# Layer 0 of a conditional residual stack as four concurrent 32-row products, in lanes staggered by three slots

## What was changed

Layer 0 is computed with 32-row products as well. The input is laid out on the host so that a partition block holds one time phase of all channels, and the layer's matrix is copied by DMA into each quadrant (`a0_rep`), as is done for the last layers. Layer 0 and the last layers share four banks (`aux_ps`), one per lane. Each of four lanes runs through all batches: layer 0 of the next batch (12 slots), 18 slots of convolution, the last layers of the batch before (12 slots), 18 slots of convolution; lane g starts 3g slots late. In the first stage all mixtures come before layer 0 of batch 0. Changes of names and of buffer places alone are left out below.

```diff
+CONV_A = 18
+LAG = 3
...
-        x_sb = two("x_sb", [P, PH, T])
+        x_sb = two("x_sb", [P, G, T])
...
-        a0_hi = two("a0_hi", [P, P], F32R)
-        a0_lo = two("a0_lo", [P, P], F32R)
+        a0_hi = two("a0_hi", [P, G, P], F32R)
+        a0_lo = two("a0_lo", [P, G, P], F32R)
         m_hi = two("m_hi", [P, G, P], F32R)
         m_lo = two("m_lo", [P, G, P], F32R)
+        a0_rep = sb("a0_rep", [P, 2, PAIR, G, P])
...
-        l0_ps = banks("l0_ps", 2)
-        y_ps = banks("y_ps", 2)
+        aux_ps = banks("aux_ps", G)
...
-            def replicate(pair, phases):
-
-                if pair >= B // PAIR:
-                    return
-                sp.wait_ge(m_out, pair + 1)
-                wait(sp, m_split, 2 * PAIR * (pair - 1))
+            def replicate(src, dst, loaded, pair, phases):
+
                 for p in phases:
                     for g in range(G):
-                        sp.dma_start(m_rep[rows(p), pair % 2, :, g, :],
-                                     m_all[rows(g), PAIR * pair:PAIR * (pair + 1), :]).then_inc(
-                                         rep_loaded[pair % 2], DMA)
+                        sp.dma_start(dst[rows(p), pair % 2, :, g, :],
+                                     src[rows(g), PAIR * pair:PAIR * (pair + 1), :]).then_inc(loaded[pair % 2], DMA)
+
+            def replicate_a0(pair, phases):
+                if pair < B // PAIR:
+                    wait(sp, a0_split, 2 * PAIR * (pair - 1))
+                    replicate(a0_all, a0_rep, a0_rep_loaded, pair, phases)
+
+            def replicate_m(pair, phases):
+                if pair < B // PAIR:
+                    sp.wait_ge(m_out, pair + 1)
+                    wait(sp, m_split, 2 * PAIR * (pair - 1))
+                    replicate(m_all, m_rep, m_rep_loaded, pair, phases)
...
+            sp.wait_ge(mix_out, NOG)
+            replicate_a0(0, range(PH))
+            replicate_a0(1, range(PH))
             load(2)
             sp.wait_ge(e_made, 1)
             sp.wait_ge(bias_out, 2)
-            replicate(0, range(PH))
+            replicate_m(0, range(PH))
+            load(3)
             for n in range(B + 2):
-                if n + 3 < B:
-                    load(n + 3)
-                pair, part = (n + 2) // 2, range(PER * (n % 2), PER * (n % 2 + 1))
-                replicate(pair, part[:1])
-                if 0 <= n - 2:
-                    store(n - 2, 1)
-                replicate(pair, part[1:])
+                part = range(PER * (n % 2), PER * (n % 2 + 1))
+                replicate_a0(n // 2 + 2, part)
+                replicate_m(n // 2 + 1, part)
+                if n + 4 < B:
+                    load(n + 4)
                 if 0 <= n - 1 < B:
                     store(n - 1, 0)
+                    store(n - 1, 1)
...
-            def layer0(n, h):
-
-                if n == 0 and h == 0:
+            def layer0_steps(n, p):
+
+                if n == 0 and p == 0:
                     pe.wait_ge(att_split, 4)
-                    pe.wait_ge(att3_ready, 1)
                     pe.wait_ge(att_t_ready, 1)
+                    pe.wait_ge(e_out, 1)
                 pe.wait_ge(a0_split, 2 * (n + 1))
-                pe.wait_ge(x_lo_done, HALVES * n + h + 1)
-                for k in range(PER):
-                    q = PER * h + k
-                    wait(pe, x1_lo_done, PH * n + q - 1)
-                    for i, (w, a) in enumerate(((a0_hi, x_hi), (a0_lo, x_hi), (a0_hi, x_lo))):
-                        mm = pe.matmul(l0_ps[:, k, :], w[n % 2][:], a[h][:, k, :], start=(i == 0), stop=(i == 2))
-                    mm.then_inc(l0_done, 1)
+
+                wait(pe, y_out, PH * (n - 3) + p + 1)
+                i, steps = 0, 3 * G
+                for g in range(G):
+                    h = g // PER
+                    if g % PER == 0:
+                        pe.wait_ge(x_lo_done, HALVES * n + h + 1)
+                    for w, a in ((a0_hi, x_hi), (a0_lo, x_hi), (a0_hi, x_lo)):
+                        mm = pe.matmul(aux_ps[:, p, :], w[n % 2][rows(p), g, :], a[h][rows(p), g % PER, :],
+                                       start=(i == 0), stop=(i == steps - 1))
+                        i += 1
+                        if i == steps:
+                            mm.then_inc(l0_done, 1)
+                        yield
...
             def out_steps(n, p):
                 pe.wait_ge(m_split, 2 * (n + 1))
                 pe.wait_ge(x2_lo_done, PH * (n + 1))
-                if n < B - 1 or p < PER:
-                    wait(pe, y_out, PH * n + p - 1)
+
+                if n + 2 < B:
+                    pe.wait_ge(x1_lo_done, PH * (n + 2) + p + 1)
+                else:
+                    pe.wait_ge(y_out, PH * (n - 1) + p + 1)
                 i, steps = 0, 3 * G
                 for g in range(G):
                     for w, a in ((m_hi, x2_hi), (m_lo, x2_hi), (m_hi, x2_lo)):
-                        mm = pe.matmul(out_bank(n, p), w[n % 2][rows(p), g, :], a[n % 2][rows(p), g, :],
+                        mm = pe.matmul(aux_ps[:, p, :], w[n % 2][rows(p), g, :], a[n % 2][rows(p), g, :],
                                        start=(i == 0), stop=(i == steps - 1))
                         i += 1
                         if i == steps:
                             mm.then_inc(y_done, 1)
                         yield
-            def lane(n, g):
-
-
-                if g >= PER and 0 <= n - 2 < B - 1:
-                    yield from out_steps(n - 2, g)
-                if n < B:
-                    yield from conv_steps(n, g)
-                if g < PER and 0 <= n - 1 < B - 1 or n == B + 1:
-                    yield from out_steps(min(n, B) - 1, g)
-
-            def turn(n):
-                quads = [lane(n, g) for g in range(G)]
-                slot, busy = 0, True
-                while busy:
-                    busy = sum([next(q, True) is None for q in quads]) > 0
-                    slot += 1
-                    if slot == 3 * G and n + 1 < B:
-                        layer0(n + 1, 1)
+            def lane(g):
+
+                for _ in range(LAG * g):
+                    yield
+                for n in range(B):
+                    if n + 1 < B:
+                        yield from layer0_steps(n + 1, g)
+                    conv = conv_steps(n, g)
+                    if 0 < n < B - 1:
+                        yield from itertools.islice(conv, CONV_A)
+                        yield from out_steps(n - 1, g)
+                    yield from conv
+                yield from out_steps(B - 2, g)
+                yield from out_steps(B - 1, g)
+
+            def in_turn(quads):
+
+                while sum([next(q, True) is None for q in quads]):
+                    pass
...
-            for i, (n, h, mixes) in enumerate(PARTS):
-                layer0(n, h)
-                if i == 1:
+            for m in range(EARLY_MIXES, MIXES):
+                if m == BIAS_MIXES:
                     bias_e()
-                for m in mixes:
-                    mixture(m)
+                mixture(m)
+            in_turn([layer0_steps(0, p) for p in range(PH)])
             for m in range(B // PAIR):
                 pair_product(m)
-            for n in range(B + 2):
-                turn(n)
-                if n + 2 < B:
-                    layer0(n + 2, 0)
+            in_turn([lane(g) for g in range(G)])
...
             act.wait_ge(e_out, 1)
-            for n in range(B + 2):
-                if 0 <= n - 2:
-                    evacuate_y(n - 2, 1)
+            for n in range(B + 1):
+                if 0 < n:
+                    x2_out(n - 1)
                 if n + 1 < B:
-                    x1_out(n + 1, 1)
-                if n < B:
-                    x2_out(n, range(0, PER))
-                if 0 <= n - 1 < B:
-                    evacuate_y(n - 1, 0)
-                if n < B:
-                    x2_out(n, range(PER, G))
-                if n + 2 < B:
-                    x1_out(n + 2, 0)
+                    x1_out(n + 1)
+                if 0 < n < B - 1:
+                    evacuate_y(n - 1)
+            evacuate_y(B - 2)
+            evacuate_y(B - 1)
...
             def split_a0(n):
-
+                pair = n // PAIR
+                src = a0_rep[:, pair % 2, n % PAIR]
+                pool.wait_ge(a0_rep_loaded[pair % 2], DMA * REP_DMAS * (pair // 2 + 1))
                 wait(pool, l0_done, PH * (n - 1))
-                nc.gpsimd.tensor_copy(a0_hi[n % 2][:], a0_all[:, n, :]).then_inc(a0_split, 1)
+                nc.gpsimd.tensor_copy(a0_hi[n % 2][:], src).then_inc(a0_split, 1)
                 pool.wait_ge(a0_split, 2 * n + 1)
-                nc.gpsimd.tensor_tensor(a0_lo[n % 2][:], a0_all[:, n, :], a0_hi[n % 2][:].bitcast(F32),
+                nc.gpsimd.tensor_tensor(a0_lo[n % 2][:], src, a0_hi[n % 2][:].bitcast(F32),
                                         ALU.subtract).then_inc(a0_split, 1)
...
-                wait(dve, l0_done, PH * (n - 1) + PER * (h + 1))
```

(100 more changed lines are left out.)

## What the kernel has to compute

```python
# x [32, 128, 2048], cond_128 [32, 128]; four residual layers, all in float32
def cond_mix(x, embedding, W0, b0, W1, b1, W2, b2, weight, bias_k):        # layers 0, 2, 3
    h = gelu(embedding @ W0 + b0); h = gelu(h @ W1 + b1)
    att = softmax(h @ W2 + b2)                                            # [32, 8]
    agg_w = einsum('bk,koi->boi', att, weight[..., 0])                    # a 128x128 matrix per batch
    return einsum('boi,bih->boh', agg_w, x) + (att @ bias_k)[:, :, None]

def grouped_conv(x, c, weight, c_weight, bias):                           # layer 1: 9 taps, 4 groups of 32
    out = conv_general_dilated(x, weight, (1,), [(4, 4)], feature_group_count=4)
    return out + (c @ c_weight.T)[:, :, None] + bias[None, :, None]

x = x + cond_mix(x, cond_128, *L0)
x = x + grouped_conv(x, cond_128, *L1)
x = x + cond_mix(x, cond_128, *L2)
x = x + cond_mix(x, cond_128, *L3)
```

## Where the time went without the edit

| what | value |
|---|---|
| median of three runs | 548.3 us |
| the profiled execution, its span | 546.15 us, 544.0 us |
| PE, PEld busy | 522.5 us (96%), 414.9 us (76%) |
| DVE, ACT, POOL busy | 320.6, 251.0, 105.2 us |
| chain that ended last, by line | cv_ps L379 49%, y_ps L399 20%, l_ps L364 17% |
| from one m_hi cast (POOL L575) to the next, steady part | 14.76 us |
| granted TensorE clock, 520-525, 525-530, 530-535, 535-540 us | 1.00, 0.89, 0.50, 0.58 |
| DMA queue q1, share of 16 engines | 43.4% |
| ACT and DVE per 128x512 evacuation (L503, L658) | 691, 747 ns |

### Its profile

The page is one execution under the profiler, slowest core; times in us unless marked ns, Lnnn a source line. Parts: engine busy times, 40 slices in busy tenths (PEclk is TensorE's granted clock), DMA queues, the critical chain, the costliest instruction groups (busy, mean ns, idle before and its releaser), DMA issues.

```text
span 544.0 us, 15422 instructions
## 1 busy us (share of the span) xinstructions
PE 522.5 (96%) x6744; PEld 414.9 (76%) x6744; DVE 320.6 (59%) x432; ACT 251.0 (46%) x416; POOL 105.2 (19%) x147
## 2 busy tenths in 40 slices
PE   3997999999999999999999999999999999999995
PEld 3766777787877787787778787778777777878784
DVE  3795465556665666565555666566656555566320
ACT  3423225554444444545555445444544555544432
POOL 3750411111111111111111111111111111110110
PEclk9999989999999999999999999999999999999996
DMA  8320435544444455555544444445555554432112
GB/s 282 145 79 13 122 101 172 169 134 151 146 155 152 153 175 176 175 177 175 170 163 138 148 140 160 148 163 176 176 175 175 173 174 150 146 108 91 79 79 117
DMA packets 35845, 80.21 MB, mean 147 GB/s; under 512 B 5811, under 2 KB 22587, under 8 KB 31811
## 3 DMA queue, kind: packets, MB, share of 16 engines
q1 hardware_dynamic: 35778, 79.23, 43.4%
HBM read 37.26 MB, written 33.55 MB: 130 GB/s over the span
## 4 chain that ended last, share of the span: by engine, by line
PE 92%; DVE 5%; DMA 1%; ACT 1%; issue 1%; SPq 0%; ACTq 0%
PE cv_ps L379 49%; PE y_ps L399 20%; PE l_ps L364 17%; PE cv_ps L326 2%; PE cv_ps L338 1%; DMA m_all<-in_mix_dram 1%; DVE a_all L624 1%; DVE y_all L624 1%; DVE x_lo L651 1%; ACT y_all L512 1%; DVE x_hi L638 1%; DVE x_lo L631 1%; PE l_ps L399 1%; DVE x_lo L658 1%; DVE att L678 0%
## 5 line engine op out<-in xcount | busy, mean ns | idle before, releaser
L379 PE MATMUL cv_ps<-x_hi,conv_hi 32*128 32x512 f32 x1536 | 213.4, 404 | 1.3 <-ACT m_all L524 0.7
L379 PE MATMUL cv_ps<-x_lo,conv_hi 32*128 32x512 f32 x1536 | 206.7, 392 | 0.0
L379 PE MATMUL cv_ps<-x_hi,conv_lo 32*128 32x512 f32 x1536 | 206.7, 392 | 0.0
L658 DVE SCALAR_TENSOR_TENSOR x_lo<-cv_ps,d_all,x_hi 128x512 fp32r<-128x512 f32 x128 | 90.1, 747 | 120.7 <-ACT x_hi L503 120.7
L503 ACT ACTIVATE x_hi<-cv_ps,d_all 128x512 fp32r<-128x512 f32 x128 | 81.2, 691 | 156.0 <-PE cv_ps L379 156.0
L651 DVE SCALAR_TENSOR_TENSOR x_lo<-l_ps,c_all,x_hi 128x512 fp32r<-128x512 f32 x128 | 90.0, 745 | 74.0 <-ACT x_hi L497 74.0
L379 PEld LDWEIGHTS cv_ps<-x_hi,conv_hi 32*128 32x128 f32 x1536 | 101.4, 184 | 34.3 <-issue 24.6
L512 ACT ACTIVATE y_all<-y_ps,e_all 128x512 f32<-128x512 f32 x126 | 80.0, 686 | 88.8 <-PE y_ps L399 88.8
L379 PEld LDWEIGHTS cv_ps<-x_lo,conv_hi 32*128 32x128 f32 x1536 | 101.8, 184 | 10.8
L399 PE MATMUL y_ps<-x_hi,m_hi 32*128 32x512 f32 x504 | 107.8, 406 | 2.2 <-ACT y_all L512 2.0
L379 PEld LDWEIGHTS cv_ps<-x_hi,conv_lo 32*128 32x128 f32 x1536 | 101.4, 185 | 10.2
(11 more groups left out here) (101 smaller groups left out, 346.2 us busy)
## 6 DMA issues: line engine op xcount, KB each, us to landing
out_dram<-y_all SPq DMA_DIRECT2D x64, 512.0 KB, 3.7
x_sb<-in_x_dram SPq DMA_DIRECT2D x31, 1024.0 KB, 6.6
m_rep<-m_all SPq DMA_DIRECT2D x256, 32.0 KB, 3.3
m_all<-in_mix_dram SPq DMA_DIRECT2D x3, 512.0 KB, 6.6
x_sb<-in_x_dram SPq DMA_DIRECT2D x2, 512.0 KB, 6.9
conv_f<-in_conv_dram SPq DMA_DIRECT2D x1, 768.0 KB, 10.0
m_rep<-in_w_dram SPq DMA_DIRECT2D x1, 512.0 KB
cw_sb<-in_c_weight_dram SPq DMA_DIRECT2D x1, 256.0 KB
```

What stands on the lines that cost most here:

```text
L379: mm = pe.matmul(cv_ps[:, g, :], w[rows(g), j, :], a[n % 2][rows(g), q, s:s + T], start=(i == 0), stop=(i == steps - 1))
L658: nc.vector.scalar_tensor_tensor(x2_lo[n % 2][:, g, :], cv_ps[:, g, :], d_all[:, n, g:g + 1], x2_hi[n % 2][:, g, :].bitcast(F32), ALU.add, ...
```

## A guess before measuring

The prediction took TensorE, never resting in the long middle part, to bound the kernel: 548.3 - 24.5 (steady batches) - 5 (start) - 7 (end) = 511.8 us. It predicted 512 us, range 505 to 522.

## On the chip

Change in run time: -4.6%.

The kernel after takes 524.97 us (median of four runs, 520.32 to 528.7) against 548.13 us before; the ratio is 0.9543 with a 95% interval of 0.9452 to 0.9634. One of the four runs (528.7 us) is over 1.5% above the fastest, and the ratio leaves it out. It is faster, but 13 us slower than forecast and outside the range.

The account below looks back on a forecast made before the run.

Parts of the forecast that it names:

- The main cause of the gain: Steady part: two passages between 32-row and full-array products per batch go; 13.95 us a batch, -24.5 us over 30 batches.
- The start: First stage: products end near 52 us instead of 55.9, layer 0 and convolution follow; gains 5 us.
- The waits in the steady part: Steady part: bank uses 4.2 us apart against 0.7 us of ScalarE and 0.75 of VectorE, so the waits hold.
- The end: From last convolution slot to end (18.4 us): full lanes at regular pace give back 6 to 8 us; sum takes 7.
- The rival that was named: DMA-issuing queue: copies stretched from 0.6 to 0.9 us make a batch 15.5 us, kernel about 571 us; chance of slower 0.04.

## Looking back

### Why the forecast had the direction right and the time wrong

**The main cause of the gain: right.** The forecast said that layer 0 gets no smaller, and that a batch gains because TensorE no longer passes from four concurrent 32-row products to full-array products and back, twice a batch. The period of a batch went from 14.76 to 13.93 us (13.95 was forecast). With one more such passage put into the kernel before, and the same work, the period rose to 15.18 us and the time by 13.5 us, from 549.6 to 563.09 us: 0.42 us a passage by the period, so the two that the change removes are 0.84 us, and 0.83 us were measured. Over 30 batches that is 24.9 us; 24.5 were forecast (its own numbers, 30 x 0.81, give 24.3). The forecast's size of one passage, 0.38 us, is slightly low: the intervals around a passage give 0.37 to 0.40 us, the periods 0.42, and where the last hundredths lie is open.

The Trainium skill, "TensorEngine Tiling (Array Packing)", section "Key Properties", says that a change of tiling mode, and not just of the tile, drains TensorE. The trace agrees: the intervals around a change of shape are 0.33 us where the others are 0.23 us. No run here shows what TensorE does inside that time.

**The start: the order right, the size 1.8 us too large.** The forecast let the lanes start at about 52 us, behind layer 0 of batch 0 and the pair products, and expected 5 us. They start at 52.4 us, and the first evacuation of a convolution comes 3.2 us earlier than before (63.8 instead of 67.0 us). Another 0.8 us, in no term of the sum, is a stretch between 60 and 80 us in which the kernel before had the clock at 0.91.

**The waits in the steady part: right.** The forecast held that the evacuations keep up. Between 60 and 480 us TensorE is busy all the time. What makes it so is the stagger: with all lanes starting together the period was 14.81 us, and the kernel took 536.64 us. The missing passages and the stagger are each worth about 0.85 us a batch, and without the stagger the evacuations would have eaten what the passages gave.

**The end: wrong, and this is the step that failed.** The forecast took 7 us off the end, because all four lanes would run at the regular pace there. It looked at the distance between two uses of a bank (18 slots) only in the middle, and not at the end, where that distance is zero in two places. Layer 0 is what stands between two convolutions on one bank, and no layer 0 stands between those of batches 30 and 31: each of the four lanes stops TensorE for its own bank. The outputs of batches 30 and 31 follow each other on one bank as well. From the evacuation of batch 30's convolution to the end the kernel before takes 33.3 us and the kernel after 38.8 us; instead of -7 us the term is +5.5 us. That is 12.5 of the 13.2 us between the forecast of 511.8 us and the measured 524.97 us.

The two places divide it. Up to the last convolution slot the kernel after takes 5.8 us longer (20.7 instead of 14.9 us), which was in no term. From that slot to the end, where the 7 us were expected, 18.1 us pass instead of 18.4. The forecast had also read the last slots of the kernel before, 0.43 us apart, as something that the regular pace would replace; they ran at half the clock (granted 0.50 from 530 to 535 us), behind waits of that kernel's own, and nothing in the forecast said why the clock would now stay up.

Two runs show it. With the last layers of batch 29 moved between the last two convolutions the four waits (5.6 us of idle time) went, the clock stayed at 1.00 through the last convolution, and the kernel took 513.53 us, 11.4 us less. With the output of batch 31 also put into the convolution's banks, it took 506.76 us, 6.8 us less again, and 11.0 us passed from the last convolution slot to the end: the expected 7 us were there to be had, once no lane waited for a bank. The first step is twice the idle time it removed. By an estimate from TensorE's rows 7.6 us of it are the waits, since each also breaks the rhythm of the slots around it (1.9 us a wait at the full clock), and 3.1 us are the clock, which had been granted at 0.60, 0.50 and 0.87 from 485 to 500 us behind these waits. The Trainium skill, "TensorE: Matmul & The Clock Gate", section "Part 1: The HAM clock gate", describes a clock gate set by how busy TensorE has been. The trace agrees: the clock fell behind the waits in both places, and where the waits were taken out it stayed at 1.00 as long as TensorE had work.

**The rival that was named: it did not decide.** The forecast named the queue that issues the DMAs as the strongest way to a slower kernel. It didn't hold up TensorE, but it came nearer than the forecast's 10.7 us of 13.95 us: 13.0 us a batch were measured, as the last section shows. The price that the forecast gave this way, 571 us, adds the slower batches to the time before and leaves out its own gains at the start and the end; with them it is about 558 us.

### What to carry to other kernels

When 32-row products and full-array products alternate, count the changes of shape in a period and read the cost of one from the intervals around it; it can be worth rewriting the odd layer in the shape of the others even though it gets no smaller. When lanes share banks, check the distance between two uses of a bank for the first and the last batch too, where the filler in between is missing. A staggered queue in which each lane waits for its own bank turns one short wait into one per lane. Price such a wait from start to start and not by its idle time, and ask what clock the slots behind it will have: here 5.6 us of idle time cost some 10.7 us by estimate, 3.1 of them through the clock.

### What the runs showed that was not expected

**The issuing queue is nearly full.** SyncE's timeline of the kernel after:

```profile
269.96 5.88 SPq L234 DMA_DIRECT2D a_rep<-a_all  x8
275.94 5.79 SPq L234 DMA_DIRECT2D m_rep<-m_all  x8
281.77 0.58 SPq L228 DMA_DIRECT2D x_sb<-in_x_dram  x1
282.40 1.59 SPq L251 DMA_DIRECT2D out_dram<-y_all  x2
284.04 6.57 SPq L234 DMA_DIRECT2D a_rep<-a_all  x8
```

Sixteen copies took 11.7 us in this round (0.73 us each), and the round from 269.96 to 284.04 us is 14.08 us with hardly a gap, a little more than TensorE's 13.93 us. From 100 to 440 us a copy took 0.71 us on average, and the queue's issues 13.0 of every 13.93 us. The forecast had taken 0.6 us, which is the median; a few copies take up to 1.9 us.

GpSimd can split a pair of layer 0's matrices only when its copies have landed. How early the split is ready shows how near the queue is to holding up TensorE. The split for batch 4 ends 10.3 us before TensorE's first use of it (81.2 and 91.5 us), that for batch 14 5.6 us, for batch 20 2.2 us (312.2 and 314.4 us), for batch 28 2.2 us and for batch 30 3.3 us. So the lead shrinks over the first twenty batches and then holds; from 240 us on the queue in turn waits now and then for VectorE and ScalarE. In the run with the last layers of batch 29 moved behind the convolution of batch 30, TensorE once waited 0.9 us for such a split, at 316 us. Whether more batches or more copies would make this queue set the pace was not tried.

**The repeatability changed with the waits.** The four runs of the kernel after lie 8.4 us apart, those with the first set of waits removed 1.8 us and those with both removed 1.3 us. That the stretch at the lower clock is what varied is likely, but not shown.
